# Windowed-ratio kernel: POOL adds the ratio of duos 60 and 61, and the last duos are stored in smaller pieces

## What was changed

Duos 60 and 61 are no longer among those that accumulate by DMA: POOL adds their ratio with a tensor_tensor instruction, as it does for the first image. SP stores duos 60 and 61 one by one, and duo 62 in two pairs, each behind its own count of `out_ready`, where before one store held duos 60 and 61 and one held duo 62. A semaphore of its own counts these last stores. `out_number` gives the count of `out_ready` at which a duo is complete.

```diff
+        tail_stored = sem("tail_stored")
...
         def accumulated(n):
-            return DUOS <= n < TOTAL - STEP_DUOS
+            return DUOS <= n < TOTAL - 2 * STEP_DUOS
+
+        def out_number(n):
+            if n < DUOS:
+                return n + 1
+            later = n - TOTAL + 2 * STEP_DUOS
+            return DUOS + 1 + later + (later >= STEP_DUOS)
...
+        def dram_pair(n, i):
+            return dram_rows(out, n)[:, i * PAIR:(i + 1) * PAIR, :]
+
+        def x_pair(n, i):
+            return x_rows(n)[:, i * PAIR:(i + 1) * PAIR, :]
...
                 if accumulated(n):
                     later = n + STEP_DUOS - 1 + RATIO_RINGS[1]
-                    if later >= TOTAL:
-                        sp.wait_ge(tail_t_ready, 2 * nth_pair(later - 1, 0) - 1)
-                        wait_added(sp, n + STEP_DUOS - 1)
-                    elif in_tail(later):
+                    if in_tail(later):
                         sp.wait_ge(tail_t_ready, 2 * nth_pair(later, 0) - 1)
...
-            for t in range(STEPS, BATCH * STEPS - 1):
+            for t in range(STEPS, BATCH * STEPS - 2):
                 store(t)
-            sp.wait_ge(out_ready, DUOS + DUO)
-            sp.dma_start(dram_rows(out, LAST - 1), x_rows(LAST - 1)).then_inc(stored[1], 16)
-            store_last_pair(sp, 0, stored[0])
-            sp.wait_ge(stored[0], 16 * (BATCH * STEPS // 2 + 1))
+            for n in range(TOTAL - 2 * STEP_DUOS, TOTAL - TAIL):
+                sp.wait_ge(out_ready, out_number(n))
+                sp.dma_start(dram_rows(out, n), x_rows(n)).then_inc(tail_stored, 16)
+            for i in range(DUO):
+                sp.wait_ge(out_ready, out_number(LAST - 1) - DUO + 1 + i)
+                sp.dma_start(dram_pair(LAST - 1, i), x_pair(LAST - 1, i)).then_inc(tail_stored, 16)
+            store_last_pair(sp, 0, tail_stored)
+            for i in range(2):
+                sp.wait_ge(stored[i], 16 * (BATCH * STEPS // 2 - 1))
+            sp.wait_ge(tail_stored, 16 * (STEP_DUOS + DUO + 1))
             sp.wait_ge(last_stored, 16)
-            sp.wait_ge(stored[1], 16 * (BATCH * STEPS // 2))
...
                     wait_added(dve, n)
                 else:
-                    dve.wait_ge(out_ready, n + 1)
+                    dve.wait_ge(out_ready, out_number(n))
```

More of the change, by code:

```diff
@@ L341, in wait_loaded1 @@
             eng.wait_ge(loaded1[j], 16 * 2 * (LATE_SETS[j][1] - LATE_SETS[j][0]))
+        def dram_pair(n, i):
+            return dram_rows(out, n)[:, i * PAIR:(i + 1) * PAIR, :]
+        def x_pair(n, i):
+            return x_rows(n)[:, i * PAIR:(i + 1) * PAIR, :]
         def store_last_pair(eng, i, done):
-            first = ROWS - DROWS + i * PAIR
             eng.wait_ge(tail_ready[i], 1)
-            eng.dma_start(out[BATCH - 1, first:first + PAIR, :, :].rearrange("h w c -> w h c"),
-                          x_rows(LAST)[:, i * PAIR:(i + 1) * PAIR, :]).then_inc(done, 16)
+            eng.dma_start(dram_pair(LAST, i), x_pair(LAST, i)).then_inc(done, 16)
         @block.sync
```

## What the kernel has to compute

```python
WINDOW = (1, 5, 20)
v = group_norm(x, G=32, eps=1e-5)          # per image and group of 6 channels
s = box_sum(box_sum(v, 1, 1), 2, 5)
num = box_sum(s * s, 3, 20)
d = box_sum(box_sum(box_sum(v * v, 1, 1), 2, 5), 3, 20)
denum = d * (c0[:, None] * c1[None, :])[None, :, :, None]   # window counts
out = x + nan_to_num(num / denum, nan=1.0)
```

## Baseline

| what | us |
|---|---|
| median of 3 runs (lowest to highest) | 364.08 (363.99 to 364.29) |
| span of the profiled execution | 361.6 |
| PE busy | 345.0 (95%) |
| DVE busy | 316.7 (88%) |
| ACT busy | 271.3 (75%) |
| POOL busy | 267.7 (74%) |
| HBM read and written | 25.17 MB each |

### One profiled run, no edit

One profiled execution on the slowest core, in us unless ns is written; L12 is line 12 of the kernel. 1 busy time (PEld: TensorE's weight loads), 2 busy tenths in 40 slices (PEclk: granted clock), 3 DMA queues, 4 the chain that ended last, 5 costly groups with the idle time before them and its releaser, 6 DMA issues.

```text
span 361.6 us, 7728 instructions
## 1 busy us (share of the span) xinstructions
PE 345.0 (95%) x2810; PEld 334.4 (92%) x2810; DVE 316.7 (88%) x663; ACT 271.3 (75%) x407; POOL 267.7 (74%) x217
## 2 busy tenths in 40 slices
PE   3999989999999999999999999999999999999991
PEld 3999979999999999999998999999999999999981
DVE  1999985666899999899997999999999999999984
ACT  1555548989899999889956777777877777778761
POOL 5000036787888888888757899999999999999833
PEclk9999999999999999999999999999999999999998
DMA  7999500389989986222222054777777676777779
GB/s 239 327 328 327 176 2 0 92 235 282 276 280 276 282 267 202 87 89 89 87 89 84 5 133 87 176 174 176 169 165 165 162 166 153 156 154 159 166 173 273
DMA packets 70837, 62.63 MB, mean 173 GB/s; under 512 B 1424, under 2 KB 66960, under 8 KB 70800
## 3 DMA queue, kind: packets, MB, share of 16 engines
q1 hardware_dynamic: 66208, 50.14, 44.8%
q0 software_dynamic: 4320, 11.80, 18.4%
q10 hardware_dynamic: 272, 0.20, 0.2%
HBM read 25.17 MB, written 25.17 MB: 139 GB/s over the span
## 4 chain that ended last, share of the span: by engine, by line
PE 76%; ACT 5%; DVE 2%; issue 1%; POOL 1%; POOLq 0%; DVEq 0%; ACTq 0%
PE N L687 24%; PE U L678 16%; PE S L678 13%; PE D L687 12%; PE D L743 5%; PE S L687 5%; ACT xs L592 2%; ACT xc L556 1%; ACT q L610 1%; ACT u L573 1%; POOL xs L464 1%; POOLq L102 0%; ACT b_r L644 0%; DVE xs L992 0%; DVE ratio L981 0%
## 5 line engine op out<-in xcount | busy, mean ns | idle before, releaser
L678 PE MATMUL S<-b,xs 128*128 128x128 f32 x564 | 72.0, 278 | 5.8 <-DMA xs<-x 5.8
L472 POOL TENSOR_TENSOR xs<-xs,ratio 128x768 f32<-128x768 f32 x32 | 58.4, 1824 | 25.8 <-DVE ratio L981 25.8
L678 PEld LDWEIGHTS S<-b,xs 128*128 128x128 f32 x564 | 68.2, 194 | 5.9 <-issue 5.8
L456 POOL TENSOR_TENSOR xs<-xs,mean_c 128x768 f32<-128x768 f32 x31 | 64.6, 2085 | 0.0
L973 DVE SCALAR_TENSOR_TENSOR N<-N,q 128x768 f32<-128x768 f32 x62 | 59.4, 958 | 2.9 <-PE N L687 2.3
L456 POOL TENSOR_TENSOR xc<-xs,mean_c 128x768 f32<-128x768 f32 x31 | 56.8, 1832 | 2.2 <-PE U L678 2.2
L610 ACT ACTIVATE q<-D 128x768 f32<-128x768 f32 x48 | 38.9, 810 | 24.1 <-PE D L743 13.7
L616 ACT ACTIVATE q<-q 128x768 f32<-128x768 f32 x62 | 52.3, 844 | 2.0
L687 PE MATMUL N<-b_r,xs 128*128 128x138 f32 (+2 forms) x384 | 52.4, 285 | 0.2 <-DVE ratio L981 0.2
L687 PE MATMUL N<-b,xs 128*128 128x138 f32 x372 | 50.0, 283 | 0.0
L687 PEld LDWEIGHTS N<-b_r,xs 128*128 128x128 f32 x384 | 48.4, 190 | 1.0 <-issue 0.4
(11 more groups left out here) (118 smaller groups left out, 657.6 us busy)
## 6 DMA issues: line engine op xcount, KB each, us to landing
out<-xs SPq DMA_DIRECT2D x31, 768.0 KB, 5.0
xs<-x SPq DMA_DIRECT2D x18, 768.0 KB, 5.4
xs<-xs POOLq DMA_DIRECT2D x30, 384.0 KB, 4.1
xs<-x SPq DMA_DIRECT2D x7, 1536.0 KB, 15.1
out<-xs SPq DMA_DIRECT2D x1, 384.0 KB, 5.2
out<-xs ACTq DMA_DIRECT2D x1, 192.0 KB, 4.6
out<-xs SPq DMA_DIRECT2D x1, 192.0 KB, 4.2
```

Source lines behind the costliest of these rows:

```text
L456: nc.gpsimd.tensor_tensor(pairs(xc_of(n)), pairs(x_flat(n)), mean, ALU.subtract)\
L472: nc.gpsimd.tensor_tensor(x_flat(n), x_flat(n), ratio_of(n), ALU.add)\
L678: mm = nc.tensor.matmul(bank[:, i, chunk], rows[:, at:at + 128], weights[:, :], start=True, stop=True)
```

## A guess before measuring

The DMA engines were taken to bound the end: from 352 us, 2.36 MB at about 322 GB/s end near 359.3 us against 360.7 us, plus a fixed 0.9 us; minus 1.3 us gives 362.8 us, range 362.2 to 363.4.

## Measured

New time over old: 0.996, so close to no change.

| what | before, us | after, us |
|---|---|---|
| median of 5 runs (lowest to highest) | 363.99 (363.93 to 364.29) | 362.73 (362.58 to 362.97) |
| span of the profiled execution | 361.6 | 360.5 |

The ratio is 0.996 with a 95% interval of 0.995 to 0.9971: 1.26 us faster. The profiled execution of after took 362.92 us.

A forecast was written before the change was run, and what follows sets the result against it.

The forecast's parts named there:

- the end is set by the DMA engines and not by compute: After DVE's last add at 356.00 us: only stores follow, DMA share still 1.04 at 357 to 358 us, 326 GB/s.
- duo 60's accumulation is worth nothing: Ahead of a stretch in which the DMA engines idle anyway: removing this accumulation should gain nothing.
- duo 61's accumulation slows the stretch together with the store of duos 58 and 59: From 351 to 353 us: both together were said to keep the full DMA engines at only 177 GB/s.
- its price lies between 1.2 us by bytes and 2.2 us by engine time: Duo 61's accumulation in the saturated stretch: 1.2 us for 0.39 MB at 326 GB/s, 2.2 us by engine time.
- The sum of minus 1.3 us: Whole kernel: an earlier end of the stores with compute end unchanged at 356.55 us, giving 362.8 us.
- The ends that it was added up from: End of the full DMA stretch: near 359.3 us with the change, against 360.7 us before.
- 1.3 us from its issue to its first bytes: Store of duos 58 and 59, waiting for DVE's quotient step at 350.06 us: estimated 1.3 us to start moving.
- 322 GB/s: Last stores from 352 us: the remaining 2.36 MB move at about this rate, ending near 359.3 us.
- the 0.9 us from the end of the full stretch to the span's end: After the last full DMA stretch: a fixed 0.9 us to the span's end, unchanged by the change.
- POOL has room for the adds: Ahead of duo 62's halves at 352.57 us: POOL idled 2.05 us, a duo takes 1.95 us, ending near 351.3 us.
- The strongest way to no gain: Last pair's stores, issued at 356.55 us, keep 4.6 us to landing; kernel stays at 364.1 us; chance within 0.2%: 0.11.

## Afterwards

### Why the prediction was right, and where it was off

The main cause: the kernel ends when the DMA engines have moved the last stores, and duo 61's accumulating DMA held those engines just as these stores came up. With the accumulation, the store of duos 58 and 59, issued at 350.69 us, moved its first packet at 353.18 us; without it, the same store issued at the same time began at 351.60 us. The kernel took 362.73 us against 363.99 us. Put back beside the changed kernel as a DMA into a buffer that nobody reads any more, at the same moment and with no store waiting for its landing, the accumulation took the gain away entirely: 364.15 us.

- **That the end is set by the DMA engines and not by compute** was right. DVE's last add begins at 356.00 us in both kernels. After it the engines are full (share 1.0) and move about 320 GB/s, until about 360.6 us before and 359.1 us after.
- **That duo 60's accumulation is worth nothing** was right. With duo 60 added by DMA again and only duo 61 by POOL, the kernel took 362.56 us. That accumulation runs before 349 us, and from 349 to 351 us the engines idle (share 0.03 and 0.04 with and without it), since the next store waits for DVE's step of duo 62 at 350.06 us. The idle stretch ahead of the last full one absorbed what was saved before it.
- **That duo 61's accumulation slows the stretch together with the store of duos 58 and 59** was a misreading. From 351 to 353 us the accumulation's queue is alone on the engines, at a share of 1.01 and 177 GB/s, and the store stands behind it. The accumulation delayed the store's first packet by 1.58 us.
- **That its price lies between 1.2 us by bytes and 2.2 us by engine time** held. The spare accumulation cost 364.15 - 362.73 = 1.42 us (the kernel before took 364.02 and 363.99 us in the two series). It raised the accumulations' share of 21.6 us on sixteen engines from 10.6% to 21.1%, which is 2.27 us. Of that, 0.67 us fell where the engines would have idled: from 351 to 352 us the share is 1.04 with it and 0.37 without. The other 1.60 us is about the delay of the first packet. The times alone, 1.26 and 1.42 us, do not tell this price from the 1.2 us by bytes; the full engines that move only 177 GB/s do.
- **The sum of minus 1.3 us** came out at minus 1.26 us, and that it came so close is partly luck. The ends that it was added up from, 359.3 us against 360.7 us, give 1.4 us and not 1.3 us. Three of its terms were off. The store of duos 58 and 59 was estimated, from no row, to need 1.3 us from its issue to its first bytes; it needed 0.9 us. (In the kernel before, the five stores issued from 304 to 343 us, each behind an accumulation, needed 1.4 to 1.7 us.) Against these 0.4 us stand 0.2 us by which the stores were slower: they moved 312 GB/s from 351.6 to 359.1 us and not 322 GB/s, with a dip to 279 GB/s from 354 to 355 us. And the 0.9 us from the end of the full stretch to the span's end, taken as fixed, were about 1.0 us before and 1.4 us after, as a last trickle (22 and then 15 GB/s) ran on from 359.25 to 359.75 us. Why the end became thinner stays open.
- **That POOL has room for the adds** was right: each took 1.82 us, and the one of duo 61 ended 1.37 us before POOL was wanted for duo 62.
- **The strongest way to no gain**, that the last pair's stores keep the 4.6 us from issue to landing, fell: ACT's store is issued at the same time and landed after 3.4 us. The end does not hang on this one store, though. With the spare accumulation it landed after 3.4 us too, and SP's store of the last pair landed last, at 361.13 us.

The finer stores, which have no term in the prediction's sum, brought nothing: with the adds alone and the stores as before, the kernel took 362.61 us (ratio 0.9943 to 0.9967 of the kernel before); with the finer stores alone 364.11 us (ratio 0.9998 to 1.0022). Nor was it the wait that counted: before, SP's queue waited 3.3 us for duo 61's accumulation to land before it could store duos 60 and 61. The kernel with the spare accumulation had no such wait and was as slow as the kernel before.

The Trainium skill, "DMA: Bandwidth & Descriptors", section "Issuing engines are not separate DMA queues", says that DMAs started by the scalar, sync or gpsimd engine run on the same 16 DMA engines and interleave. The traces agree that they share the engines: the accumulation from POOL's queue holds up SP's store, which without it reaches 315 GB/s from 352 to 353 us. They do not show the two interleaving here: from 351 to 353 us no packet of the store moves, before or with the spare accumulation. For this case the measurement decides.

### What to carry to other kernels

Where a kernel ends on queued stores, look at the share of the DMA engines over the last microseconds, and at which queue fills them. Here the share stayed at 1.0 until 1.0 to 1.4 us before the end; traffic taken out of that stretch shortened the kernel, and neither the size of the stores nor the wait of one of them counted. Price a transfer by the engine time of its own queue and not by its bytes alone, less what of it falls where the engines would idle; here that gave 1.6 us, somewhat more than the 1.26 to 1.42 us measured. Traffic saved ahead of an idle stretch of the engines was worth nothing, however busy they were before it. Whether a store moved forward into that idle stretch would gain as well was not tried.

### What was not expected of the hardware

An accumulating DMA that was issued about 1 us ahead of a store, on another queue, kept that store waiting altogether and did not share the engines with it: the store's first packet came 2.5 us after its issue instead of 0.9 us, when over 95% of the accumulation's bytes were on their way. Why the engines did not take up the store earlier is not shown.

Issuing a store took SP far longer right behind another store. In the timeline of after, the 768 KB store of duos 58 and 59 holds SP for 0.37 us, and the 384 KB store right behind it for 2.46 us:

```profile
350.69 0.37 SPq L386 DMA_DIRECT2D out<-xs  x1
351.11 2.46 SPq L404 DMA_DIRECT2D out<-xs  x1
```

In the four kernels of the experiments the store issued right behind that of duos 58 and 59 held SP for 2.1 to 2.6 us; what holds it is not shown. It cost nothing that the times show: with the spare accumulation SP issued its part of the last pair only at 357.44 us instead of 356.59 us, and the engines were still full. Whether the dip to 279 GB/s from 354 to 355 us of the changed kernel comes from it stays open. In the kernel with duo 60's accumulation put back, SP's stores of duos 60 and 61 held the queue for 2.79 us in all, and no such dip is seen (318 GB/s from 353 to 355 us).

An accumulating DMA of 384 KB from SBUF to SBUF took about 2.3 us of all sixteen engines (10.6% of 21.6 us), where a store of the same size took 1.25 us (43.5% for 2.95 MB).
